# Cross-attention on one core: both column halves of the value products in one 256-column accumulator

**Profile.** The page is one execution under the profiler, slowest core; times in us unless marked ns, Lnnn a source line. Parts: engine busy times, 40 slices in busy tenths (PEclk is TensorE's granted clock), DMA queues, the critical chain, the costliest instruction groups (busy, mean ns, idle before and its releaser), DMA issues.

```text
span 1141.4 us, 27436 instructions
## 1 busy us (share of the span) xinstructions
PE 1088.4 (95%) x10984; PEld 376.2 (33%) x10984; DVE 995.5 (87%) x1216; ACT 982.7 (86%) x1850; POOL 258.6 (23%) x442
## 2 busy tenths in 40 slices
PE   4869999999999999999999999999999999998995
PEld 2113333333333333333333333333333333332332
DVE  4979999999999899989999999989999899999901
ACT  2648899888998899978998889988999889988993
POOL 3000510135102521035101440034101351012000
PEclk8559999999999999999999999999999999999997
DMA  8960033101421024211421024210231113220000
GB/s 262 345 208 4 12 94 113 35 27 33 140 52 45 17 52 123 50 47 20 135 69 45 15 50 123 51 43 19 69 117 45 39 19 87 51 45 20 2 2 11
DMA packets 50161, 78.16 MB, mean 68 GB/s; under 512 B 8616, under 2 KB 42416, under 8 KB 50032
## 3 DMA queue, kind: packets, MB, share of 16 engines
q1 hardware_dynamic: 43304, 55.08, 18.9%
q10 hardware_dynamic: 3528, 14.32, 3.8%
q0 software_dynamic: 3200, 6.98, 1.8%
HBM read 57.71 MB, written 2.10 MB: 52 GB/s over the span
## 4 chain that ended last, share of the span: by engine, by line
PE 85%; DVE 5%; DMA 4%; issue 3%; ACT 2%; ACTq 0%; POOL 0%; POOLq 0%; DVEq 0%
PE PO L602 37%; PE PX L594 19%; PE PM L539 18%; PE PX L522 4%; DVE peaks L889 4%; DMA probs<-in_mask_flat 3%; PE PX L625 2%; PE PX L646 2%; PE PX L511 1%; ACT probs L808 1%; DMA bkv_sb<-in_bkv 1%; PE PX L533 1%; ACT probs L772 1%; PE PM L576 0%; PE PX L636 0%
## 5 line engine op out<-in xcount | busy, mean ns | idle before, releaser
L889 DVE TENSOR_REDUCE peaks<-PM 128x2 f32<-128x802 f32 x984 | 918.9, 987 | 64.2 <-PE PM L539 54.7
L808 ACT ACTIVATE probs<-PX 128x512 f32<-128x512 f32 (+1 forms) x1664 | 885.4, 596 | 55.1 <-PE PX L594 51.1
L602 PE MATMUL PO<-probs,v_op 128*32 128x256 f32 x6656 | 516.8, 390 | 0.6 <-ACT o_sb L778 0.6
L539 PE MATMUL PM<-k_op,q_op 48*128 48x401 bf16 x2048 | 377.3, 345 | 24.2 <-DMA k_op<-k_part 8.6
L594 PE MATMUL PX<-q_op,k_op 51*128 51x512 bf16 (+1 forms) x1664 | 345.7, 385 | 7.2 <-POOL flag L1013 6.9
L602 PEld LDWEIGHTS PO<-probs,v_op 128*32 128x32 f32 x6656 | 138.9, 108 | 221.7 <-issue 153.9
L539 PEld LDWEIGHTS PM<-k_op,q_op 48*128 48x128 bf16 x2048 | 102.4, 94 | 268.1 <-issue 102.4
L594 PEld LDWEIGHTS PX<-q_op,k_op 51*128 51x128 bf16 (+1 forms) x1664 | 114.1, 95 | 188.7 <-ACT probs L808 161.3
L1004 POOL TENSOR_TENSOR att<-oq_sb,recip 128x128 f32<-128x128 f32 x32 | 12.9, 403 | 431.9 <-DVE recip L920 431.9
L974 POOL CAST max_part<-neg_max 128x16 bf16<-128x16 f32 x32 | 6.3, 198 | 255.3 <-DVE neg_max L880 255.3
L522 PE MATMUL PX<-ctxT_sb,wkv_sb 128*128 128x400 f32 (+1 forms) x128 | 52.3, 536 | 1.7 <-DMA bkv_sb<-in_bkv 1.7
(11 more groups left out here) (72 smaller groups left out, 344.9 us busy)
## 6 DMA issues: line engine op xcount, KB each, us to landing
probs<-in_mask_flat ACTq DMA_DIRECT2D x16, 800.5 KB, 12.3
ctxT_sb<-in_ctxT SPq DMA_DIRECT2D x24, 400.0 KB, 6.2
maskT_sb<-in_maskT SPq DMA_DIRECT2D x8, 896.0 KB, 6.8
mask_sb<-in_maskN POOLq DMA_DIRECT2D x8, 800.5 KB, 6.5
mask_sb<-in_maskN SPq DMA_DIRECT2D x8, 800.5 KB, 4.6
maskT_sb<-in_maskT SPq DMA_DIRECT2D x8, 640.0 KB
k_op<-k_part SPq DMA_DIRECT2D x63, 75.0 KB
ctxT_sb<-in_ctxT SPq DMA_DIRECT2D x8, 401.0 KB, 8.9
```

The costliest lines, as they stand in the source:

```text
L539: return nc.tensor.matmul(out, lhsT=q_op[p][TILE * u:TILE * u + PAD, col:col + P], rhs=k_op[p][TILE * u:TILE * u + PAD, s0:s0 + MB + 1], s ...
L602: last = nc.tensor.matmul(PO[32 * j:32 * j + VW, a:a + L], lhsT=v_op[p][0:n, st, j % 2, :], rhs=probs[0:n, ring, j, a:a + L], start=st == ...
L808: nc.scalar.activation(probs[0:n, (ST * p + st) % PRING, half * 2 + u, :], PX[use % 3][0:n, :], ACT.Exp).then_inc(px_taken, 1)
L889: nc.vector.tensor_reduce(peaks[:, pair % 2, :, g, lt, c], PM[mod][:, :, 0:MB + 1], axis=AX.X, op=ALU.max)\
```

**Starting point.**

| | before |
|---|---|
| time, median of 3 runs | 1143.97 us (1142.53 to 1146.43) |
| the profiled execution: its time, its span | 1143.52 us, 1141.4 us |
| TensorE matmuls busy | 1088.4 us, 95% of the span |
| VectorE busy | 995.5 us, 87% |
| ScalarE busy | 982.7 us, 86% |
| GpSimd busy | 258.6 us, 23% |
| chain that ended last, by engine | PE 85%, DVE 5%, DMA 4%, issue 3%, ACT 2% |

**Computes.**

```python
q = hidden_state @ Wq + bq; k = encoder_hidden_state @ Wk + bk; v = encoder_hidden_state @ Wv + bv
q = q.reshape(b, l, KVH, GROUPS, HD).transpose(0, 2, 3, 1, 4)     # KVH 8, GROUPS 4, HD 8
k = k.reshape(b, s, KVH, HD).transpose(0, 2, 1, 3)
v = v.reshape(b, s, KVH, HD).transpose(0, 2, 1, 3)
scores = jnp.einsum('bkgld,bksd->bkgls', q, k) / sqrt(HD) + encoder_attention_mask[:, :, None, :, :]
attn = jax.nn.softmax(scores, axis=-1)
out = jnp.einsum('bkgls,bksd->bkgld', attn, v)
out = out.transpose(0, 3, 1, 2, 4).reshape(b, l, H) @ Wo + bo
x = out + hidden_state
return (x - mean(x)) * rsqrt(var(x) + EPS) * gamma + beta
```

**Change tried.** The V operand gets 48 columns per tile and head, with the 8 values and the one in the middle and zeros around them. Read at columns 16 to 47 it puts its products into rows 0 to 15 of a group of 32, read at columns 0 to 31 into rows 16 to 31, with zeros added to the other rows. So both halves add into the same 256 columns of PO. The copies of the result are 256 columns wide, two transposes follow instead of four, and the rows of Wo are put in the new order on the host.

```diff
+HALF_ROWS = VW // 2
...
-        v_op = [sb(f"v_op{p}", [P, ST, 2, VW]) for p in range(PAIRS)]
+        v_op = [sb(f"v_op{p}", [P, ST, 2, VW + HALF_ROWS]) for p in range(PAIRS)]
...
-        o_sb = sb("o_sb", [P, HALF])
-        oq_sb = sb("oq_sb", [P, 2 * LT * 4, VW])
+        o_sb = sb("o_sb", [P, L])
+        oq_sb = sb("oq_sb", [P, 2 * LT * 4, HALF_ROWS])
...
             def values_half(p, st, part):
-                n, ring, a = tile_rows(st), (ST * p + st) % PRING, part * L
+                n, ring, a, w = tile_rows(st), (ST * p + st) % PRING, part * L, (1 - part) * HALF_ROWS
                 for j in range(4):
-                    last = nc.tensor.matmul(PO[32 * j:32 * j + VW, a:a + L], lhsT=v_op[p][0:n, st, j % 2, :],
+                    last = nc.tensor.matmul(PO[32 * j:32 * j + VW, 0:L], lhsT=v_op[p][0:n, st, j % 2, w:w + VW],
                                             rhs=probs[0:n, ring, j, a:a + L], start=st == 0 and part == 0,
                                             stop=st == ST - 1, skip_group_check=True)
...
             def turn_result(pair, bank, use):
...
-                for c in range(4):
-
-                    o = (c % 2 * 2 + c // 2) * P
-                    last = nc.tensor.transpose(bank[:, o:o + P], o_sb[:, c * P:(c + 1) * P], ident_f[:])
+                for lt in range(LT):
+                    last = nc.tensor.transpose(bank[:, lt * P:(lt + 1) * P], o_sb[:, lt * P:(lt + 1) * P], ident_f[:])
...
-                nc.scalar.activation(o_sb[:], PO[:], ACT.Copy).then_inc(po_taken, 1)
+                nc.scalar.activation(o_sb[:], PO[:, 0:L], ACT.Copy).then_inc(po_taken, 1)
...
-                nc.scalar.activation(oq_sb[:].rearrange("p c d -> p (c d)"), bank[:], ACT.Copy).then_inc(px_taken, 1)
+                nc.scalar.activation(oq_sb[:].rearrange("p c d -> p (c d)"), bank[:, 0:L], ACT.Copy).then_inc(px_taken, 1)
...
-                nc.gpsimd.tensor_copy(v_op[p][:, :, :, 0:HD],
+                nc.gpsimd.tensor_copy(v_op[p][:, :, :, HALF_ROWS:HALF_ROWS + HD],
...
-                nc.gpsimd.memset(v_op[p][:, :, :, HD:HD + 1], 1.0).then_inc(const_step, 1)
+                nc.gpsimd.memset(v_op[p][:, :, :, HALF_ROWS + HD:HALF_ROWS + HD + 1], 1.0).then_inc(const_step, 1)
```

More of the change, by code:

```diff
@@ L1124 @@
     bkv = np.concatenate([np.asarray(L0_xattn_bv), np.asarray(L0_xattn_bk)]).reshape(P, 1)
-    wo = np.asarray(L0_xattn_Wo).reshape(PAIRS, 2, 2, 2, HD, D).transpose(0, 3, 2, 1, 4, 5).reshape(KT, P, D).transpose(1, 0, 2)
+    wo = np.asarray(L0_xattn_Wo).reshape(PAIRS, 2, 2, 2, HD, D).transpose(0, 2, 1, 3, 4, 5).reshape(KT, P, D).transpose(1, 0, 2)
     arrays = {
```

**Predicted.** The prediction took TensorE to bound the kernel. Transposes saved over 32 pairs, 9.4 us, plus 0.4 us of copies behind the last pair made about 9.8 us: from 1143.97 to 1134.0 us, range 1130.0 to 1140.0.

**After the run.** The edit hardly moved the run time (-0.47%).

| | before | after |
|---|---|---|
| time, median | 1144.72 us (6 runs, 1142.53 to 1146.43) | 1138.95 us (6 runs, 1137.50 to 1141.85) |
| ratio after to before | | 0.9953, 95% interval 0.9941 to 0.9966 |
| the profiled execution: its time, its span | 1143.52 us, 1141.4 us | 1141.85 us, 1139.8 us |

What follows compares the result with a forecast made beforehand.

Steps and rivals of the forecast that it cites:

- TensorE bounds the kernel: In a middle batch TensorE is busy for 129.39 of 130 us, against VectorE's 120.87 and ScalarE's 118.03.
- Two transposes are worth 0.29 us, half of four: Result path, per pair: four transposes take 0.59 and 0.58 us, so dropping two saves about 0.29 us, 9.4 over 32 pairs.
- What TensorE no longer does comes off the end: Work removed from TensorE, 9.4 us of transposes over 32 pairs, should shorten the total time; ScalarE's savings mostly should not.
- The rival, that freed time becomes waits for VectorE or ScalarE: Fixed step order turns TensorE's freed 0.29 us per pair into waits; time stays near 1143.5 us; within 0.3%: chance 0.14.
- Its other half, that adding both halves into the same columns costs matmul time: Matmuls of both halves lose what the transposes give; time stays near 1143.5 us; chance 0.14 for within 0.3%.
- ScalarE's copies lose 216 ns each, off the path: Two result copies per pair, 512 to 256 columns: 600 to about 384 ns, 13.8 us of ScalarE, mostly off the path.
- The tail saves 0.4 us in the copies: Behind the last pair the two ScalarE copies stand in a row, so their shortening saves 0.4 us of time.
- The larger fill of the V operand at the start: At the start, GpSimd fills the padded V operand longer, ahead of its long wait for the projections; no size given.

**Why the prediction was right in direction and too large in size.**

A slot is the stretch of one pair; the fixed order of steps has one string for each of the four pairs of a batch. The main cause of the gain is what was forecast: two of four transposes per pair are gone from TensorE, on whose path they lay. The main cause of the shortfall is that in two of the four slots ScalarE and VectorE are due at most 0.03 us before TensorE, so that of the 0.22 us freed there 0.19 us turned into waits.

- **TensorE bounds the kernel.** Right at the transposes of slots 0 and 1, which stand before value products: there 0.21 and 0.22 us of the 0.22 freed came off. Not right in slots 2 and 3, where the busy time of 129.39 of 130 us said the same but TensorE was all but tied with two others. Nor is it so all along the other slots: with VectorE's reductions shortened by a quarter of their columns the kernel before took 1132.0 us, 12 us less.
- **Two transposes are worth 0.29 us, half of four.** The mis-sized term. Four took 0.59 us on the chain and two take 0.37 us, from the first to the next matmul: a step of 0.11 us for each, and a remainder of 0.15 us per group that stays. So 32 pairs free 7.0 us, not 9.4. Halving a group's time halves its fixed part as well, which is not there to be saved.
- **What TensorE no longer does comes off the end.** The step that failed in half of the slots. Slots 2 and 3 became 0.03 us shorter, not 0.22; 15 such slots (all but the last one of all) keep back 15 x 0.19 = 2.9 us. Three score chunks in a row stand ahead of the transposes there. ScalarE works them off at 0.48 us each, and the second score chunk behind the transposes needs the bank of the third. Next comes a peak chunk whose bank VectorE frees only after two reductions, 1.80 us behind the peak chunk that had the bank before. The kernel before needed 1.83 us for that stretch, so only 0.03 us could be gained. With VectorE's reductions shortened by a quarter of their columns, kernels with two and with four transposes still differed by only 0.03 and 0.02 us in these slots, since ScalarE held the score chunk. With the exponentials shortened by an eighth of their columns the score chunk came 0.16 us sooner, but VectorE held the peak chunk and the value products started no sooner, 1.23 us behind the transposes. With the value products alone moved ahead of the peak chunk the kernel took 1139.85 us, no less than the 1138.95 us, since ScalarE held the score chunk as before. With the exponentials shortened and the value products moved ahead of the peak chunk, kernels with two and with four transposes differed by 0.20 and 0.21 us in these slots.
- **The rival, that freed time becomes waits for VectorE or ScalarE.** It was named, but as a case of all or nothing at 1143.5 us; it came true in half of the slots. Its other half, that adding both halves into the same columns costs matmul time, did not: 391 ns a matmul against 390, and slots 0 and 1 kept all that the transposes freed.
- **ScalarE's copies lose 216 ns each, off the path.** Right: from 600 to 387 and 398 ns. The Trainium skill, "VectorE: DVE Perf Modes", section The TRN2 errata, has a row for ScalarE reading PSUM, 172 cycles and one per column at 1.2 GHz; an estimate from it is 213 ns less for 256 columns fewer, and the trace agrees with 213 ns at the copy to `o_sb` and 202 ns at the copy to `oq_sb`.
- **The tail saves 0.4 us in the copies.** Right: with the transposes, 0.65 us from the copy to the reciprocal, 2.04 us before and 1.39 after.
- **The larger fill of the V operand at the start.** It took 4.4 us instead of 3.0 on GpSimd, ahead of that engine's wait, as said. No cost of it shows: the first score chunk started at 76.3 to 77.7 us in the three traces with the smaller operand and at 76.4 to 77.8 us in the five with the larger one.

The sum by the traces: 3.96 us from the second pair to the last score chunk and the tail's 0.65 us make 4.6 us, inside the measured 3.9 to 6.8 us. The forecast was 9.8 us; the mis-sized transposes take 2.4 us from it and the waits in slots 2 and 3 take 2.9 us.

**What to carry to other kernels.**

When one engine seems to bound a kernel and others are over nine tenths busy, look at the very place of the saving and ask how long before the engine gets there the bank that it needs next comes free: that slack, not the time removed, capped the gain here (0.03 us, to be read before the change: two reductions of VectorE take 1.80 us, and TensorE came to that bank again after 1.83 us). Where two waits end within 0.03 us of each other, taking away either alone can show next to nothing at that place; here only both together did. The price of one transpose in its group was its step (0.11 us), not the group's time shared out (0.15 us).

**What the runs showed of the hardware that was not expected.**

- TensorE's clock rose at different times from one execution to the next: in the profiled execution after the change it was granted 0.50 (1.2 GHz) throughout 84 to 94 us, in the one before the change 0.91 on average in the same window. With the later rise the first pair took 2.5 us longer, half as much as the whole change brings, so a single trace can hide a change of this size, and the stretch from the second pair on is the better comparison.
- VectorE mattered far more than its 120.9 of 130 us suggests: reductions shortened from 987 to 782 ns made the kernel before 12 us faster, though TensorE stood at 129.39 of 130 us busy.
